# An attention and feed-forward kernel: a weight's remainder and a transpose moved in the opening, the clip and the ratios moved in the quantised tail

### What does this kernel compute?

```python
# x: 16 x 112 x 256, ctx: 16 x 375 x 256
x = x + cross_attention(layernorm(x), ctx, Wq, Wk, Wv, Wo, bo)   # 16 heads of 64
x = x + (routed_expert + shared_expert)(layernorm(x))            # two experts, top 1, hidden 1024
x = x + softmax_attention(layernorm(x), ctx, ctx, mask)          # one head of 256
# the tail: a linear layer in 8 bits
x2 = layernorm(x)
x_scale = maximum(abs(x2).max() / 127.0, 1e-5)
x_int8 = clip(round(x2 / x_scale), -128, 127)
x = x + (x_int8 @ weight_int8.T) * x_scale * weight_scale.T + bias
```

### What was edited?

In the opening, VectorE's `piece_lo(3)` moves from before the first batch to between the first visit's query and key remainders, ahead of `step_rest(3)`. The transposed tokens of batch 1 go into `HEADS_BANK` instead of `TOKENS_BANK`, without the wait for that bank; the first mix into `HEADS_BANK` waits for their copy. In the tail, the clip of the ratios, until now an operation of VectorE on 112 x 1024 f32 before the rounding, is done by VectorE after the rounding, in the copy of the transposed numbers out of the bank, which was ScalarE's. Two of four ratios of each group are ScalarE's, in the last group too. `out_scale` is made by ScalarE, not GpSimd; GpSimd gets a small operation whose result nobody reads. The last token group is centred by ScalarE, and the square roots of the first twelve columns come before the last four centrings. Fewer constant transposes are asked of TensorE, and its order in the tail is written out.

```diff
-            tokens_out(0, t, TOKENS_BANK)
+            tokens_out(0, t, HEADS_BANK)
...
+                        if first and c == 0 and v == 0:
+                            piece_lo(3)
                         step_rest(3)
...
             piece_lo(2)
-            piece_lo(3)
...
+                    elif isinstance(u, int) and u == 0:
+                        eng.wait_ge(xn_t_ready[0], 2)
...
-                        if v == 1 and t is not None:
+                        if v == 1 and first and c == 0:
+                            turn_tokens(0, t, HEADS_BANK)
+                        elif v == 1 and t is not None:
                             eng.wait_ge(proj_used[1], later_units.all(1))
                             turn_tokens(0, t, TOKENS_BANK)
...
-        VECTOR_RATIOS = (2, 2, 2, GB)
+        VECTOR_RATIOS = (2, 2, 2, 2)
...
# ScalarE
             attn_out(B - 1)
-            for t in range(B - 5, B - 1):
-                centre(t)
-            eng.wait_ge(abs_zeroed, 2)
-            for cols in (slice(0, B - 4), slice(B - 4, B)):
+            centre(B - 5)
+            eng.wait_ge(abs_zeroed, 2)
+            last_root(slice(0, B - 4))
+            for t in range(B - 4, B):
+                centre(t)
+            last_root(slice(B - 4, B))
...
-            xi_out(0)
-            xi_out(1)
+            eng.wait_ge(late_loaded, 16 * 3)
+            eng.activation(out_scale[:, :], ws_col[:, :], ACT.Copy, scale=x_scale[:, 0:1]).then_inc(out_scale_ready, 1)
+            ratios(3)
             eng.wait_ge(out_scale_ready, 1)
-            eng.wait_ge(late_loaded, 16 * 3)
-            answers_out(0)
-            xi_out(2)
-            answers_out(1)
-            xi_out(NG - 1)
-            answers_out(NG - 2)
-            answers_out(NG - 1)
+            for i in range(NG):
+                answers_out(i)
...
# VectorE
-            eng.tensor_scalar(centred[(B - 1) % CENTRED], x_all[:, B - 1, :], norm4.moments[:, B - 1, 0:1], None,
-                              ALU.subtract).then_inc(last_centred, 1)
...
             def quantise(i):
-                if VECTOR_RATIOS[i] < GB:
-                    eng.wait_ge(ratio_ready, i + 1)
+                eng.wait_ge(ratio_ready, i + 1)
                 eng.wait_ge(own_ratio_ready, sum(VECTOR_RATIOS[:i + 1]))
-                eng.tensor_scalar(ratio[i % 2][:, :], ratio[i % 2][:, :], QMAX, -QMAX - 1.0, ALU.min, ALU.max) \
-                   .then_inc(clipped, 1)
-                eng.wait_ge(clipped, i + 1)
...
+            def clip_turned(i):
+                eng.wait_ge(xi_turned, i + 1)
+                if i >= 2:
+                    eng.wait_ge(acc_ready, KT * (i - 1))
+                eng.tensor_scalar(xi_t[i % 2][:, :, :], bank_b[i % 2][:, 0:KT * GT]
+                                  .rearrange("p (k t) -> p k t", k=KT), QMAX, -QMAX - 1.0, ALU.min, ALU.max) \
+                   .then_inc(xi_t_ready, 1)
...
             own_ratios(0)
             own_ratios(1)
-            for i in range(NG):
-                quantise(i)
-                if i + 2 < NG:
-                    own_ratios(i + 2)
+            quantise(0)
+            own_ratios(2)
+            quantise(1)
+            clip_turned(0)
+            own_ratios(3)
+            quantise(2)
+            clip_turned(1)
+            quantise(3)
+            clip_turned(2)
+            clip_turned(3)
...
# TensorE
-            turn_identity(66)
+            turn_identity(58)
...
+            turn_integers(0)
+            turn_identity(6)
+            turn_integers(1)
+            products(0)
+            turn_identity(4)
+            turn_integers(2)
+            products(1)
+            turn_integers(3)
+            products(2)
+            turn_answers(0)
+            products(3)
+            for i in range(1, NG):
+                turn_answers(i)
```

More of the change, by code:

```diff
@@ L167, in build_program @@
         out_scale = sb("out_scale", [P, KT])
+        behind = sb("behind", [P, KT])
         abs_row = sb("abs_row", [P, 1])
@@ L343, in build_program @@
         centred_ready = sem("centred_ready")
-        last_centred = sem("last_centred")
         root_step = sem("root_step")
@@ L375, in build_program @@
         ratio_ready = sem("ratio_ready")
-        clip_ready = sem("clip_ready")
+        rounded_ready = sem("rounded_ready")
         own_ratio_ready = sem("own_ratio_ready")
-        clipped = sem("clipped")
         xi_turned = sem("xi_turned")
@@ L865, in _ @@
             eng.partition_all_reduce(abs_all[:, :], abs_row[:, :], P, bass.bass_isa.ReduceOp.max).then_inc(all_max, 1)
-            eng.wait_ge(late_loaded, 16 * 3)
-            eng.wait_ge(scale_step, 4)
-            eng.tensor_scalar(out_scale[:, :], ws_col[:, :], x_scale[:, 0:1], None, ALU.mult) \
-               .then_inc(out_scale_ready, 1)
+            eng.wait_ge(abs_zeroed, 2)
+            eng.tensor_scalar(behind[:, :], ident[:, 0:KT], 1.0, None, ALU.mult)
         @block.scalar
@@ L1156, in _, with last_root @@
                     centre(t - 5)
-            attn_out(B - 1)
-            for t in range(B - 5, B - 1):
-                centre(t)
-            eng.wait_ge(abs_zeroed, 2)
-            for cols in (slice(0, B - 4), slice(B - 4, B)):
+            def last_root(cols):
                 eng.wait_ge(norm4.step, min(2 * cols.stop + 1, 2 * B))
@@ L1164, in _ @@
                    .then_inc(root_ready, 1)
+            attn_out(B - 1)
+            centre(B - 5)
+            eng.wait_ge(abs_zeroed, 2)
+            last_root(slice(0, B - 4))
+            for t in range(B - 4, B):
+                centre(t)
+            last_root(slice(B - 4, B))
             def ratios(i):
                 if i >= 2:
-                    eng.wait_ge(clip_ready, i - 1)
+                    eng.wait_ge(rounded_ready, i - 1)
                 for j in range(VECTOR_RATIOS[i], GB):
@@ L1175, in ratios @@
                 o.then_inc(ratio_ready, 1)
[L1177 to L1182, removed]
             def answers_out(i):
@@ L1726, in largest_rest @@
             def largest_rest(t):
-                if t < B - 1:
-                    eng.wait_ge(centred_ready, t + 1)
+                eng.wait_ge(centred_ready, t + 1)
                 eng.tensor_reduce(extreme[:, t:t + 1], centred[t % CENTRED], AX.X, ALU.max, apply_absolute_value=True) \
@@ L1788, in _ @@
             last_moments(B - 1)
-            eng.wait_ge(extreme_step, B - CENTRED)
-            eng.wait_ge(norm4.step, 2 * B)
-            eng.tensor_scalar(centred[(B - 1) % CENTRED], x_all[:, B - 1, :], norm4.moments[:, B - 1, 0:1], None,
-                              ALU.subtract).then_inc(last_centred, 1)
             largest_rest(B - 3)
             largest_rest(B - 2)
-            eng.wait_ge(last_centred, 1)
             largest_rest(B - 1)
@@ L1837, in quantise @@
                 eng.tensor_scalar(xi[i % 3][:, :, :].rearrange("s g d -> s (g d)"), ratio[i % 2][:, :],
-                                  ROUND_MAGIC, ROUND_MAGIC, ALU.add, ALU.subtract).then_inc(clip_ready, 1)
+                                  ROUND_MAGIC, ROUND_MAGIC, ALU.add, ALU.subtract).then_inc(rounded_ready, 1)
+            def clip_turned(i):
[5 more added lines that the diff above has]
+                   .then_inc(xi_t_ready, 1)
             def add_answers(i):
@@ L2311, in turn_integers @@
                     eng.wait_ge(ident_b_ready, 1)
-                eng.wait_ge(clip_ready, i + 1)
+                eng.wait_ge(rounded_ready, i + 1)
                 if i >= 2:
```

### What did one profiled run look like?

How to read it: one execution, slowest core, us unless ns; L and a number is a source line. 1 busy time by engine, 2 the same in 40 slices (tenths; PEclk the granted TensorE clock), 3 DMA queues, 4 the chain that set the end, 5 groups by cost and what they waited for, 6 DMA issues and landing times.

```text
span 912.6 us, 19767 instructions
## 1 busy us (share of the span) xinstructions
PE 896.5 (98%) x6741; PEld 791.6 (87%) x6741; DVE 595.6 (65%) x1604; ACT 538.1 (59%) x1286; POOL 262.9 (29%) x354
## 2 busy tenths in 40 slices
PE   8899999999999999999999999999999999999997
PEld 7788888998888898889888888987898999998776
DVE  7688666667666667665766666666774666438767
ACT  4665655566555655655566555566572555456875
POOL 1443343333433343442443343244000000033200
PEclk9999999999999999999999999999999999999999
DMA  9402000000000000000000000000252043345522
GB/s 280 141 3 111 1 24 18 6 17 5 22 0 22 17 5 17 5 22 17 5 17 5 17 22 5 1 6 7 104 181 87 1 136 130 110 144 172 171 69 81
DMA packets 29629, 50.24 MB, mean 55 GB/s; under 512 B 2976, under 2 KB 24240, under 8 KB 27808
## 3 DMA queue, kind: packets, MB, share of 16 engines
q1 hardware_dynamic: 28048, 45.97, 16.2%
q0 software_dynamic: 1536, 3.67, 1.3%
HBM read 41.37 MB, written 8.26 MB: 54 GB/s over the span
## 4 chain that ended last, share of the span: by engine, by line
PE 89%; DVE 6%; issue 2%; ACT 1%; DMA 0%; POOL 0%; DVEq 0%
PE bank L1921 28%; PE bank L1950 10%; PE bank L1969 9%; PE bank L2078 8%; PE bank L1935 8%; PE bank L2174 8%; PE bank L1990 5%; PE bank L1894 4%; PE bank L2279 2%; PE bank L2261 2%; PE bank L2138 1%; PE bank L1867 1%; DVE neg_max L1347 1%; PE bank L2268 1%; PE bank L1903 1%
## 5 line engine op out<-in xcount | busy, mean ns | idle before, releaser
L806 POOL TENSOR_TENSOR probs<-probs,row_rcp 112x375 f32<-112x375 f32 x256 | 209.4, 842 | 385.8 <-DVE row_rcp L1353 384.5
L932 ACT ACTIVATE probs<-bank,neg_max 112x375 f32<-112x375 f32 x256 | 144.5, 570 | 57.2 <-DVE neg_max L1347 57.1
L1950 PE MATMUL bank<-ident,probs 112*125 112x112 f32 x768 | 129.0, 277 | 1.8 <-DVE probs_t L1358 1.8
L1950 PEld LDWEIGHTS bank<-ident,probs 112*125 112x125 f32 x768 | 113.5, 187 | 18.5 <-issue 3.5
L1347 DVE TENSOR_REDUCE neg_max<-bank 112x1 f32<-112x375 f32 x256 | 123.3, 539 | 8.8 <-PE bank L1935 8.7
L1358 DVE COPY probs_t<-bank 125x336 f32<-125x336 f32 x128 | 64.8, 507 | 60.8 <-PE bank L1950 56.7
L904 ACT ACTIVATE k_parts<-bank 128x376 fp32r<-128x376 f32 x128 | 62.1, 485 | 68.5 <-PE bank L1921 68.5
L1921 PE MATMUL bank<-ctx_hi,down_hi 128*128 128x376 f32 x256 | 96.3, 376 | 2.9 <-DVE q_parts L1334 1.8
L907 ACT ACTIVATE v<-bank 125x512 f32<-125x512 f32 x96 | 57.5, 599 | 63.0 <-PE bank L1921 63.0
L1338 DVE TENSOR_TENSOR k_parts<-bank,k_parts 128x376 fp32r<-128x376 f32 x128 | 69.8, 547 | 31.0 <-ACT k_parts L904 29.7
L1969 PEld LDWEIGHTS bank<-probs_t,v 125*64 125x64 f32 x1536 | 74.0, 137 | 16.3 <-issue 16.1
(11 more groups left out here) (245 smaller groups left out, 1999.3 us busy)
## 6 DMA issues: line engine op xcount, KB each, us to landing
ctx_raw<-in_ctx_t SPq DMA_DIRECT2D x16, 375.0 KB, 3.4
stage<-in_ffn_up SPq DMA_DIRECT2D x5, 1024.0 KB, 5.8
stage<-in_ffn_down SPq DMA_DIRECT2D x5, 1024.0 KB, 6.9
ring_late<-in_ctx_t SPq DMA_DIRECT2D x10, 375.0 KB, 5.9
ring_late<-in_ctx_n SPq DMA_DIRECT2D x10, 375.0 KB
routed<-xn SPq DMA_DIRECT2D x1, 2240.0 KB, 9.8
rows_in<-routed SPq DMA_DIRECT2D x5, 448.0 KB, 6.2
answers<-y_rows SPq DMA_DIRECT2D x10, 224.0 KB, 2.6
```

The lines of the kernel that those rows point to most:

```text
L806: eng.tensor_tensor(probs[s][:, :], probs[s][:, :], row_rcp[:, s:s + 1].broadcast_to([S, C]), ALU.mult).then_inc(probs_ready, 1)
L932: eng.activation(probs[r][:, :], SCORE_BANKS[i][0:S, 0:C], ACT.Exp, bias=neg_max[:, r:r + 1], accum_out=row_sum[:, r:r + 1]).then_inc(exp_ ...
L1950: t = eng.transpose(turn_bank(i, project)[0:CJ, j * S:(j + 1) * S], probs[QUAD * v + i][:, j * CJ:(j + 1) * CJ], ident[0:S, 0:S])
```

### What were the times without the change?

| | before |
|---|---|
| median of three runs | 914.81 us |
| profiled execution, its own time | 914.61 us |
| span of its profile | 912.6 us |
| TensorE busy | 896.5 us (98%) |
| VectorE busy | 595.6 us (65%) |
| ScalarE busy | 538.1 us (59%) |
| GpSimd busy | 262.9 us (29%) |
| chain that ended last: TensorE, VectorE, ScalarE | 89%, 6%, 1% |

### What was expected?

TensorE was taken to bound the kernel wherever the change acts at the start. Gains of 1.1 + 0.7 + 0.9 + 0.6 = 3.3 us, less 0.3 us lost to VectorE's pace, gave 911.8 us, range 910.4 to 913.2.

### What happened to the run time?

The kernel needs nearly the same time, 0.41% less.

| | before | after |
|---|---|---|
| median | 915.75 us (5 runs, 913.82 to 915.85) | 910.92 us (5 runs, 910.11 to 911.52) |
| ratio of the times, 95% interval | | 0.9959 (0.9948 to 0.9970) |
| span of the profiled execution | 912.6 us | 908.4 us |
| TensorE, VectorE, ScalarE busy | 896.5, 595.6, 538.1 us | 894.0, 593.8, 535.5 us |

By the ratio the kernel became 0.41% faster, which is 3.8 us; the medians of these five runs are 4.8 us apart. The five runs of before lay high.

The account below looks back on a forecast made before the run.

Parts of the forecast that it names:

- 0.3 us for losses: Soon after the opening, where VectorE sets the pace: an estimated 0.3 us of the gain lost.
- the tail behind the scale: Tail: last products about 1 us earlier, then eight additions of 0.65 us on VectorE leave an estimated 0.3 us.
- VectorE's copy out of the bank with the clip in it: Tail: four copies taken over from ScalarE, estimated at 1.0 us each on VectorE, so its work grows a little.
- the order: Tail: gain expected in order, last products about 1 us earlier, with answers 1 to 3 still to be added.
- Centring of the last tokens on ScalarE: Tail, ahead of the scale: the centring leaves VectorE's chain, 0.35 us.
- The split behind the maxima: Opening: wv's second-half split, 1.22 us, falls into VectorE's idle time, cutting TensorE's 1.85 us wait by about 1.1 us.
- The tokens in the heads' bank: Opening: token transposes no longer wait 0.69 us for ScalarE to empty the last v product's bank, 0.7 us.
- The clock: Opening, 26.2 to 30.0 us: most of the 0.55 clock goes with the shorter wait, 0.9 of at most 1.5 us.

### Why was the prediction right in its direction and its range, and which terms were not?

The main cause of the measured outcome is the tail. The new tail alone, with the old opening, made the kernel 2.65 us faster (ratio 0.9971, interval 0.9961 to 0.9981); the two moves of the opening alone brought 1.1 us (ratio 0.9988, 0.9977 to 0.9998). The product of the two ratios is 0.9959, the ratio measured for the whole change. In the tail, the clip went into the copy out of the bank, and VectorE makes this copy, in 0.62 us, instead of ScalarE: from the first ratio to the end of the last addition it is 14.18 us, where it was 15.99.

The forecast was 911.8 us, in a range of 910.4 to 913.2, and 910.92 us was measured. It had the direction and was 0.9 us short, with most of the gain in the opening (2.7 us, less 0.3 us for losses) and little in the tail (0.6 us). That was the wrong way round: at full clock the traces have 1.46 us in the opening and 2.26 us in the tail. An opening booked about 0.9 us too high made up for part of a tail booked 1.7 us too low, and that the measured time lies in the range is in part luck.

**The step that failed: the tail behind the scale, taken for 0.3 us and measured at 1.81.** The forecast priced VectorE's copy out of the bank with the clip in it at 1.0 us, from the 0.94 us that ScalarE had needed. It takes 0.62 us. The Trainium skill, "VectorE: DVE Perf Modes", section "Why PSUM operands drop a tier", allows a single-source operation on bf16 from a bank two elements a cycle and one on f32 only one, and the table of the section "The TRN2 errata — SBUF-src ops pay a fixed extra latency per instruction" gives an estimate of (120 + 896/2) / 0.96 GHz = 0.59 us; the trace agrees with 0.62, and an f32 copy of 336 columns out of a bank took 0.50 us, near the 0.48 of the same table at one element a cycle, an estimate too. With an additional operation that held VectorE 0.30 us longer for each copy, so that the copy came to about 0.9 us, the stretch grew by 0.86 us. So more than half of the missing 1.5 us is the price of the copy.

**The rest is the order, which the forecast undercounted.** It had the last products ending about 1 us earlier. They end 9.44 us after the first ratio (899.26 + 0.92 less 890.74), against 12.60 us before (904.90 + 0.92 less 893.22): 3.16 us earlier, and with the dearer copy 2.29 us. Four clips left VectorE's chain between ratio and rounding, and each of these cost the chain 0.72 us, since the rounding waited for its result (start to start, 894.51 to 895.23 before), while a rounding whose successor waits for nothing of it costs 0.61 us (895.18 to 895.79 after). The forecast counted one length for all. And it set all four copies against the four clips, while only two of them stand ahead of the last rounding: that starts 5.58 us after the first ratio, against 8.20 before (896.32 and 901.42), 2.62 us earlier. Four clips (2.88 us, start to start) and two ratios (0.65) less two copies (1.07) are 2.46 us of this. The remaining half microsecond of the 3.16 lies behind the last rounding, where ScalarE no longer copies between its answers, no longer waits 0.65 us for `out_scale`, and TensorE turns one group of answers ahead of the last products instead of two; no run takes these apart. It was right that the additions give part back: from the last products to the last addition it is 4.74 us, against 3.39, so 1.35 us of the 3.16 was returned, as the answers of three groups instead of two are still to be turned and added.

**That VectorE takes the copy, and not only drops the clip, is what brings the gain.** With the four copies left on ScalarE and the clip left out of the computation, the stretch from first ratio to last addition took 15.73 us, 0.26 less than before: ScalarE's copies of 0.9 us and its answers then ran back to back. This is shown for a ScalarE that also makes two ratios of the last group; with these left on VectorE it was not run.

**Centring of the last tokens on ScalarE: taken for 0.35 us, measured at 0.45** (last update of x to first ratio, 4.99 to 4.54 us, the same with the tail alone). The chain had 0.56 us from the last tokens' mean and variance to the last maxima (889.80 to 890.36), with the centring and a wait in it, and has 0.10 now (887.77 to 887.87): start to start it cost more than its 0.35 us. The table load of 1.28 us ahead of the square roots now runs from 884.72, before the last update at 886.20, and no longer behind it (889.37, the update at 888.23). It was not what ended the wait before: the square roots behind it ended at 891.15 us, VectorE's last maxima at 891.42. Without its move it might have become so.

**The split behind the maxima: taken for 1.1 us, 0.56 kept.** The wait for the query remainder fell as foreseen: with the split alone moved from 1.85 to 0.71 us, by 1.14. (The profile after has 0.25 us there, but 0.44 us of waiting stands earlier, for a late copy by ScalarE.) But VectorE had no idle time to spare at the new place: the split ran into its copy of the turned weights, and TensorE waited 0.37 us there; between the two transposes on either side of this wait it took 2.00 us (27.49 to 29.49) instead of 1.48 (28.75 to 30.23 in the old opening at full clock). The forecast had a general 0.3 us for such losses; they were about 0.5, some 3 us behind the split.

**The tokens in the heads' bank: taken for 0.7 us, measured at 0.90**, the difference of the opening without and with it (16.90 and 15.99 us from the first to the third scores). The medians don't show it, 913.36 us with the split alone and 913.25 us with both, but the executions at a mean clock of 0.999 or more do: 913.24 us (8) and 912.35 us (4) on average.

**The clock: taken for 0.9 us, and not a gain of the change that these runs show.** The forecast read a granted clock of 0.55 over 3.8 us, near the lower level of 1.2 GHz, as a consequence of the 1.85 us wait ahead of it, present in every execution. The same opening with the same wait (1.80 to 1.84 us) ran at 1.00 in three other profiled executions, with the new tail and with two variants of it, and took 17.43 to 17.46 us from first to third scores instead of 18.94. So the wait alone doesn't bring the low clock. The Trainium skill, "TensorE: Matmul & The Clock Gate", section "What's actually happening", says of the slow matmuls at a kernel's start that the same kernel shows different numbers of them from run to run. At the start itself the traces have nothing of it, 1.00 up to 8 us in all eight, but later in the opening the same variation shows. Whether the shorter wait makes this low stretch rarer stays open: the kernel after was at a mean clock of 0.998 once in five runs and never lower, that of before at 0.998 or 0.997 in 16 of thirty, but so was the one with both opening moves and the old tail in 6 of ten, while that with only the new tail, and the full wait, was so in 3 of nine. And filling the wait with transposes, which should answer it, gave a ratio of 0.9989 with an upper bound of 0.9999, too near to 1 to say more.

Together: at full clock 1.46 us from the opening and 2.26 us from the tail make 3.7 us, which meets the 3.8 us against the thirty runs of before. At a mean clock of 0.999 or more the executions with only the opening changed were 1.42 us faster than those of before (912.35 and 913.77 us on average), those with only the tail changed 2.33 us (911.44); the four of the whole change, from a separate series, average 910.70 us, 3.1 us less and not the sum of 3.75, but they lie up to 1.4 us apart. The 4.2 us between the two profiled spans is another sum: it has 1.48 us of clock in it, less 0.69 us that the opening of the profiled execution after began later, 0.22 us in the long middle and 0.09 us at the end.

### What carries over to other kernels?

Price an operation by its own engine, source and data type, not by what another engine needed for the same copy; a bf16 copy out of a bank was 0.62 us on VectorE, with the clip in it, and 0.9 us on ScalarE. When work is taken off a chain of small operations on one engine, count start to start, as an operation of 0.69 us cost the chain 0.72 us where the next one waited for its result and 0.61 us where it didn't, and count only what stands ahead of the result that the next engine waits for. And before a stretch at a low clock is booked as a gain, look whether other executions of the same code show it.

### What did the runs show of the hardware?

- VectorE's clip from a bank, bf16 to bf16, takes 0.62 us for 128x896 and 0.38 us for 128x448, start to start 0.53 and 0.30 us.
- The same rounding, 0.69 us on 112x1024, is followed 0.61 us after its start by an operation that needs nothing of it (895.18 to 895.79), and 0.72 us after by one that waits until it has read its buffer (892.03 to 892.75).
- The low clock falls at different places in the same code. One execution of the kernel with both opening moves had it between 8 and 12 us, where the clock was 0.54 and 0.61 in windows of 2 us, another, of the new tail with the copies on ScalarE, between 8 and 14 us (0.79, 0.50 and 0.86), a third, of the kernel before, between 26 and 30 us; the other five profiled executions had none while TensorE worked. In seven of the eight it also fell in the last 4 us, behind TensorE's last product (0.63 to 0.96 in windows of 4 us), which lowers the mean clock where TensorE has nothing left to do. The average times of the kernel before at the two ends of the mean clock differ by 1.4 us, about a third of the gain that was to be measured.
- The start of the first scores, with the same products ahead of it, scattered from 19.01 to 20.68 us over the eight traces. In the profile after, ScalarE waited 2.11 us in it for the load of wv.
